# Row-wise Fourier step over half the spectrum, first image loaded in halves, a new order of the steps, and unread products on TensorE

## The edit

- The first image is loaded in two transfers of 256 KB; "split" and "split2" work on halves, and the gram tiles of image 0 wait for the halves one after the other.
- TensorE's list begins with seven products of 512 columns of a constant tile (`fill`, bf16), which nobody reads ("warm"), ahead of gram.0.0; "gap" and "xconv" of image 0 now stand behind gram.0.3 and gram.0.0. Another 21 of them stand between the steps behind energy.0.0 near the end.
- The transform takes rows instead of columns first (another layout of the tables, contiguous runs of 32 in "xproj" and "y"). "s2" makes 208 columns in place of 256, "sq", "pw", "mag" and "msum" work on 80 in place of 128 columns, and "energy" takes 5 products in place of 8, with tables that count the mirrored half.
- "gain" takes 2 instructions of VectorE in place of 4; a factor of 0.2 goes into `unturn`.
- All lists of steps have a new order, and the banks of PSUM are dealt anew.

```diff
+K2H = K2 // 2 + 1
+MH = K2H * M
...
 PE_TEXT = (
-    "gap.0.0@0 xconv.0.0@1 gram.0.0@2 gram.0.1@4 gram.0.2@6 gram.0.3@0 gram.0.4@2 gram.0.5@4 gram.0.6@6 mix.0.0@0 "
-    "gram.0.7@2 mix.0.1 xconv.1.0@4 mix.0.2 gram.1.0@6 mix.0.3 gap.1.0@5 gram.1.1@2 mid.0.0 gram.1.2@6 mid.0.1 "
...
-    "mid.1.1 val1.0.0@2 score.0.6@0 qkproj.1.0@4 score.0.7@6 xconv.2.0@5 val1.1.0@2 score.1.0@0 gap.3.0@6 "
-    "shift1.0.0@7 score.1.1@4 score.1.2@6 gram.2.0@0 scoreT.0.0@4 score.1.3@6 scoreT.0.1@4 score.1.4@2 "
...
-    "energy.0.0@4 selT.0.0@4 region.0.0@4 xproj.3.0@2 coefT.0.0@3 xturn.3.0@2 i1.0.0@3 s1.3.0@2 i2.0.0@3 s2.3.0@2 "
-    "wout.0.0@6 coefT.1.0@3 wout.0.1 i1.1.0@3 energy.1.0@0 i2.1.0@1 wout.1.0@4 coefT.2.0@3 wout.1.1 i1.2.0@2 "
-    "selT.1.0@3 region.1.0@6 i2.2.0@7 wout.2.0@0 coefT.3.0@2 wout.2.1 i1.3.0@3 i2.3.0@4 wout.3.0@6 wout.3.1")
+    "warm.0.0@7 warm.0.1@6 warm.0.2@7 warm.0.3@6 warm.0.4@7 warm.0.5@6 warm.0.6@7 gram.0.0@0 xconv.0.0@2 "
+    "gram.0.1@4 gram.0.2@6 gram.0.3@0 gap.0.0@3 gram.0.4@4 gram.0.5@6 mix.0.0@0 gram.0.6@4 mix.0.1 gram.0.7@2 "
...
+    "score.0.2@6 mix.1.2 score.0.3@4 mix.1.3 score.0.4@0 score.0.5@6 mid.1.0 mid.1.1 score.0.6@4 score.0.7@0 "
+    "gram.2.0@2 val1.1.0@6 qkproj.1.0@4 shift1.0.0@5 val1.0.0@0 xconv.2.0@5 scoreT.0.0@6 score.1.0@2 scoreT.0.1@4 "
...
+    "xturn.2.0@0 nearT.3.1@2 s1.2.0@5 chanT.3.0@4 s2.2.0@5 join.3.0@0 join.3.1 energy.0.0@4 warm.0.7@7 warm.0.8@6 "
+    "warm.0.9@3 warm.0.10@7 warm.0.11@6 warm.0.12@3 warm.0.13@7 warm.0.14@6 warm.0.15@4 warm.0.16@7 warm.0.17@6 "
+    "warm.0.18@3 selT.0.0@4 warm.0.19@7 warm.0.20@6 region.0.0@4 warm.0.21@7 warm.0.22@6 warm.0.23@3 coefT.0.0@4 "
+    "warm.0.24@7 xproj.3.0@6 i1.0.0@7 xturn.3.0@6 coefT.1.0@2 coefT.2.0@3 s1.3.0@0 i2.0.0@1 s2.3.0@0 wout.0.0@4 "
+    "i1.1.0@2 wout.0.1 energy.1.0@6 i2.1.0@7 i1.2.0@1 wout.1.0@2 i2.2.0@0 selT.1.0@7 warm.0.25@1 region.1.0@6 "
+    "wout.1.1 warm.0.26@7 coefT.3.0@1 wout.2.0@4 i1.3.0@0 wout.2.1 i2.3.0@7 warm.0.27@6 wout.3.0@2 wout.3.1")
...
-            sp.dma_start(xin[:, 0, :], x[0]).then_inc(x_in[0], 16)
+            for h in range(2):
+                hc = slice(h * HALF, (h + 1) * HALF)
+                sp.dma_start(xin[:, 0, hc], x[0][:, hc]).then_inc(x_in[0] if h else x_first, 16)
...
                 elif name == "gram":
-                    wait(pe, "xl_ready", b)
+                    if b:
+                        wait(pe, "xl_ready", b - 1)
                     t = begin(step)
                     for h in range(2):
                         ho = slice(h * HALF, (h + 1) * HALF)
+                        if b == 0:
+                            pe.wait_ge(split_0, 2 * (h + 1))
...
-                    x3v = xin[:, b, :].rearrange("p (r j) -> p j r", j=CH)
+                    x3v = xin[:, b, :].rearrange("p (a j w) -> p j a w", j=CH, w=W)
...
-                            last = mm(t[g * G:(g + 1) * G, 0:2 * P], s1[z][:, at:at + G],
-                                      twist[:, g, k * P:(k + 2) * P], k == 0, k == 1, True)
+                            last = mm(t[g * G:(g + 1) * G, 0:P + MH], s1[z][:, at:at + G],
+                                      twist[:, g, k * P:(k + 1) * P + MH], k == 0, k == 1, True)
+                    end(step, last)
+                elif name == "warm":
+                    pe.wait_ge(fill_ready, 1)
+                    t = begin(step)
+                    end(step, mm(t, fill[:, 0:P], fill[:], True, True))
...
-                    for j in range(K2):
+                    for j in range(K2H):
                         last = mm(t[0:len(ims), 0:NBINS + 3], msum[:, ims[0]:ims[-1] + 1, j], bins[:, j, :],
-                                  j == 0, j == K2 - 1)
+                                  j == 0, j == K2H - 1)
...
+            vec.memset(fill[:], 1.0).then_inc(fill_ready, 1)
             for step in DVE_STEPS:
...
                 elif name == "split":
-                    dve.wait_ge(x_in[b], 16)
-                    inc(vec.tensor_copy(xh[:], xin[:, b, :]), "xh_ready", b)
+                    dve.wait_ge(x_in[0] if i else x_first, 16)
+                    vec.tensor_copy(xh[:, hc], xin[:, b, hc]).then_inc(split_0, 1)
...
-                    inc(vec.tensor_scalar(e[:, :, :, 0:nb], tv, 1.0, None, ALU.min), "enh_ready", b)
+                    inc(vec.scalar_tensor_tensor(out=e, in0=tv[:, 0], scalar=1.0, in1=gains[:].to_broadcast([P, K2, nb]),
+                                                 op0=ALU.min, op1=ALU.add), "enh_ready", b)
                     wait(dve, "enh_ready", b)
-                    inc(vec.tensor_tensor(e2_, e[:, 0, :, 0:nb], e[:, 1, :, 0:nb], ALU.add), "gain_chain", b)
-                    wait(dve, "gain_chain", b, 0)
-                    inc(vec.tensor_tensor(g_, e2_, gains[:, :, 1:2].to_broadcast([P, K2, nb]), ALU.mult),
-                        "gain_chain", b)
-                    wait(dve, "gain_chain", b, 1)
-                    inc(vec.tensor_tensor(e2_, g_, gains[:, :, 0:1].to_broadcast([P, K2, nb]), ALU.add), "gain_ready", b)
+                    inc(vec.scalar_tensor_tensor(out=g_, in0=tv[:, 1], scalar=1.0, in1=e, op0=ALU.min, op1=ALU.add),
+                        "gain_ready", b)
```

More of the change, by code:

```diff
@@ L133 @@
            x2_ready=2, e2_ready=2, join_full=2, zneg_ready=2, zexp_ready=2, zelu_ready=2, x3_ready=2,
-           y_full=2, y_ready=2, gain_chain=2)
+           y_full=2, y_ready=2)
 IN_TURNS = """qhi_ready khi_ready low_ready dup_ready v1h_ready v1_ready nmax1_ready sum1_ready log1_ready shf_ready
@@ L151 @@
     s2=lambda i: [("hart_ready", 0)], energy=lambda i: [("es_ready", 0)], selT=lambda i: [("selT_ready", 0)],
-    region=lambda i: [("enh_ready", 0)], coefT=lambda i: [("coefT_ready", 0)], i1=lambda i: [("d_ready", 0)],
+    region=lambda i: [("gain_ready", 0)], coefT=lambda i: [("coefT_ready", 0)], i1=lambda i: [("d_ready", 0)],
     i2=lambda i: [("xe_ready", 0)], wout=lambda i: [("y_ready", 1)])
-ONE_BANK = "gap xconv qkproj asproj chan chanT xproj xturn s1 s2 energy selT region coefT i1 i2 shift1 shift2".split()
+ONE_BANK = "warm gap xconv qkproj asproj chan chanT xproj xturn s1 s2 energy selT region coefT i1 i2 shift1 shift2".split()
 SHARES = dict(mix=("mix", 0), mid=("mix", 0), attH=("attH", 0), attL=("attH", 0), join=("join", 0), wout=("wout", 0))
@@ L216, in conv_seq @@
         unturn = sb("unturn", [P, 2, P])
-        bins = sb("bins", [P, K2, NBINS + 3])
-        gains = sb("gains", [P, K2, 2])
+        bins = sb("bins", [P, K2H, NBINS + 3])
+        gains = sb("gains", [P, K2, 1])
         identb = sb("identb", [P, P], BF16)
@@ L244, in conv_seq @@
         biasb = sb("biasb", [3, 2, P], BF16)
+        fill = sb("fill", [P, HALF], BF16)
         ones = sb("ones", [3, HALF], BF16)
@@ L266, in conv_seq @@
         s1 = two("s1", [P, 2 * P])
-        sq = two("sq", [P, 2 * P])
+        sq = two("sq", [P, 2, MH])
         hart = sb("hart", [P, B, P])
-        power = sb("power", [P, B, P])
+        power = sb("power", [P, B, MH])
         mag = power
-        msum = sb("msum", [P, B, K2])
+        msum = sb("msum", [P, B, K2H])
         es = two("es", [B, NBINS + 3])
@@ L278, in conv_seq @@
         selT = two("selT", [NBINS, B], BF16)
-        enh, enh2, gain = [two(n, [P, k, K2, B]) for n, k in (("enh", 2), ("enh2", 1), ("gain", 1))]
+        enh, gain = two("enh", [P, K2, B]), two("gain", [P, K2, B])
         coef = [m2[:, k * P:(k + 1) * P] for k in (0, 1)]
@@ L292, in conv_seq @@
             xrow_ready a1_ready s1_ready sq_ready hart_ready power_ready mag_ready msum_ready es_ready pick sel_ready selT_ready
-            enh_ready gain_chain gain_ready coef_ready coefT_ready d_ready xe_ready y_full y_ready""".split()
+            enh_ready gain_ready coef_ready coefT_ready d_ready xe_ready y_full y_ready""".split()
         s = {n: [ctx.enter_context(nc.semaphore(f"{n}_{k}")) for k in range(2 if n in IN_TURNS else 1)]
@@ L297, in conv_seq @@
         x_in = [ctx.enter_context(nc.semaphore(f"x_in{b}")) for b in range(B)]
+        split_0, x_first, fill_ready = [
+            ctx.enter_context(nc.semaphore(n)) for n in ("split_0", "x_first", "fill_ready")]
         weights_in, const_in, table_in, region_sem, out_written = [
@@ L353, in begin @@
                 for name, b, i in PRIOR[step]:
+                    if name == "warm":
+                        pe.wait_ge(filled[BANK[name, b, i]], NTH[name, b, i])
+                        continue
                     for sem, at in LAST_READER[name](i):
@@ L381, in _ @@
                     pe.wait_ge(x_in[b], 16)
+                    if b == 0:
+                        pe.wait_ge(x_first, 16)
                     pe.wait_ge(weights_in, 16 * 5)
@@ L702, in _ @@
                     t = take(("s2", b, 0))
-                    inc(go(sq[z][:], t[:, 0:2 * P], ACT.Square), "sq_ready", b)
+                    inc(go(sq[z][:], t[:, 0:2 * P].rearrange("p (k c) -> p k c", k=2)[:, :, 0:MH], ACT.Square),
+                        "sq_ready", b)
                 elif name == "mag":
@@ L811, in _ @@
```

(48 more changed lines are left out.)

## The program it belongs to

```python
# x: (4, 128, 32, 32), n = 1024 positions
# block 0
mm1 = softmax(einsum('bci,bcj->bij', xr, xr))            # "gram"
mm2 = einsum('boi,bij->boj', w_conv @ xr, mm1)           # "xconv", "mix"
x = gap @ mm2 + x                                        # "gap", "mid"
# block 1
attn = softmax(einsum('bci,bcj->bij', q, k))             # "qkproj", "score", "scoreT"
x = gamma[0] * einsum('bcj,bij->bci', v, attn) + x       # "val1", "attH", "attL"
# block 2: softmax over 3 x 3 neighbours ("near") and over neighbouring channels ("chan"),
# then elu and a blend with x ("join", "elu", "zelu", "x3")
# block 3
x_proj = einsum('mc,bchw->bmhw', w_in, x)                # "xproj"
fs = fftshift(fft2(x_proj, norm='ortho'))                # "s1", "s2"
mag_avg = abs(fs).mean(axis=1)                           # "sq", "pw", "mag", "msum"
energy = segment_sum(mag_avg * high_mask, bin_idx, 90)   # "energy"
# two peak angles of the smoothed energy ("pick", "selT"); gain 1.2 within 15 degrees
# of one of them ("region", "gain"), 0.8 at other high frequencies, 1.0 at low ones
x_enh = ifft2(ifftshift(fs * gain), norm='ortho').real   # "coef", "i1", "i2"
out = x + einsum('cm,bmhw->bchw', w_out, x_enh)          # "wout", "y"
```

## The kernel as it stood

| | before |
|---|---|
| time, median of 3 (range) | 300.69 us (299.44 to 301.28) |
| the profiled execution: its own time, its span | 299.84 us, 298.1 us |
| TensorE busy | 270.0 us, 91% of the span, 1483 products |
| VectorE busy | 215.6 us, 72% |
| ScalarE busy | 187.1 us, 63% |
| GpSimd busy | 92.1 us, 31% |
| granted TensorE clock, mean | 0.989 |
| chain that ended last | TensorE 73%, VectorE 9%, GpSimd 6%, ScalarE 5% of the span |

### One profiled run, no edit

The page is one execution under the profiler, slowest core; times in us unless marked ns, Lnnn a source line. Parts: engine busy times, 40 slices in busy tenths (PEclk is TensorE's granted clock), DMA queues, the critical chain, the costliest instruction groups (busy, mean ns, idle before and its releaser), DMA issues.

```text
span 298.1 us, 4383 instructions
## 1 busy us (share of the span) xinstructions
PE 270.0 (91%) x1483; PEld 180.1 (60%) x1483; DVE 215.6 (72%) x326; ACT 187.1 (63%) x355; POOL 92.1 (31%) x102
## 2 busy tenths in 40 slices
PE   1999999996799999999999999889999989894983
PEld 0875455355467867765668556457766758662462
DVE  4185778879799878756468867899999774629273
ACT  1465357878697765737728768799649658282420
POOL 1005004407075358607303010354367742000000
PEclk9999999999799999999999999999999999999899
DMA  7920000101000000000000000000000000000033
GB/s 206 383 95 2 0 0 2 52 0 49 1 3 0 1 0 2 1 0 3 0 2 1 1 0 2 2 0 0 3 0 2 1 1 3 1 3 0 2 141 141
DMA packets 4375, 8.27 MB, mean 28 GB/s; under 512 B 1102, under 2 KB 1870, under 8 KB 4354
## 3 DMA queue, kind: packets, MB, share of 16 engines
q1 hardware_dynamic: 4354, 8.00, 7.9%
HBM read 5.83 MB, written 2.10 MB: 27 GB/s over the span
## 4 chain that ended last, share of the span: by engine, by line
PE 73%; DVE 9%; POOL 6%; ACT 5%; issue 4%; DMA 2%; SPq 1%; DVEq 0%; POOLq 0%; ACTq 0%
PE psum L349 71%; POOL e1h L1026 3%; ACT e L663 2%; POOL ks L1019 1%; ACT psum L654 1%; DVE nmax L859 1%; DMA qs<-row 1%; DVE e1l L875 1%; POOL qs L1016 1%; DMA ident<-in_ident_in 1%; DVE xin L906 1%; DVE shf L864 1%; SPq L321 1%; DVE zz L901 0%; DVE ks L849 0%
## 5 line engine op out<-in xcount | busy, mean ns | idle before, releaser
L1026 POOL CAST e1h<-e 128x1024 fp32r<-128x1024 f32 x32 | 43.9, 1373 | 40.2 <-ACT e L663 33.9
L825 DVE TENSOR_REDUCE nmax<-psum 128x1 f32<-128x1024 f32 x32 | 38.8, 1219 | 15.8 <-PE psum L349 15.2
L634 ACT ACTIVATE e<-psum,nmax 128x1024 f32<-128x1024 f32 x32 | 35.6, 1114 | 16.6 <-DVE nmax L825 7.6
L663 ACT ACTIVATE e<-psum 128x1024 f32<-128x1024 f32 x32 | 32.7, 1026 | 19.9 <-PE psum L349 13.7
L875 DVE TENSOR_TENSOR e1l<-e,e1h 128x1024 fp32r<-128x1024 f32 x32 | 40.0, 1260 | 6.7 <-POOL e1h L1026 6.6
L859 DVE TENSOR_REDUCE nmax<-psum 128x1 f32<-128x1024 f32 x32 | 38.5, 1218 | 5.8 <-PE psum L349 5.6
L654 ACT ACTIVATE psum<-psum,nmax 128x1024 f32<-128x1024 f32 x32 | 34.8, 1088 | 7.6 <-DVE nmax L859 7.0
L349 PE MATMUL psum<-ks,qs 96*128 96x512 f32 (+2 forms) x96 | 28.7, 392 | 3.1 <-ACT e L663 1.0
L349 PE MATMUL psum<-e,v0n 128*64 128x512 f32 x128 | 30.9, 604 | 0.0
L349 PE MATMUL psum<-qs,ks 96*128 96x512 f32 (+2 forms) x96 | 28.4, 382 | 1.8 <-DMA qs<-row 1.0
L349 PE MATMUL psum<-xh 128*128 128x512 f32 x64 | 28.3, 442 | 0.3 <-ACT psum L654 0.2
(11 more groups left out here) (174 smaller groups left out, 490.7 us busy)
## 6 DMA issues: line engine op xcount, KB each, us to landing
xin<-in_x SPq DMA_DIRECT2D x4, 512.0 KB, 5.6
out<-xin SPq DMA_DIRECT2D x8, 256.0 KB, 2.1
twist<-in_twist_in SPq DMA_DIRECT2D x1, 768.0 KB, 7.3
zz<-in_region_in SPq DMA_DIRECT2D x2, 360.0 KB, 3.6
untwist<-in_untwist_in SPq DMA_DIRECT2D x1, 512.0 KB, 7.7
bins<-in_bins_in SPq DMA_DIRECT2D x1, 372.0 KB, 7.5
zz<-in_near_in SPq DMA_DIRECT2D x1, 288.0 KB, 4.4
rw<-in_rows_w SPq DMA_DIRECT2D x1, 256.0 KB, 3.1
```

What stands on the lines that cost most here:

```text
L634: inc(go(e0[:, E0_AT[b, i], :], t[:, :], ACT.Exp, bias=nmax0[z][:, i:i + 1], accum_out=sum0[z][:, i:i + 1]), "e0_ready", b)
L663: inc(go(e1[:, E1_AT[b, i], :], t[:, :], ACT.Exp), "e1_ready", b)
L825: inc(vec.tensor_reduce(nmax0[z][:, i:i + 1], t[:, :], AX.X, ALU.max, negate=True), "nmax0_ready", b)
L1026: done(gp.tensor_copy(e1h[:, EH_AT[b, i], :], e1[:, E1_AT[b, i], :]), "e1h_ready", b, i)
```

## A guess before measuring

The prediction took TensorE to set the pace at the start; gains of 4.3 (start), 1.1 (clock), 1.5 (shorter steps) and 1 us (order) sum to 7.9 us, making 292.8 us, range 288.8 to 297.2 us.

## On the chip

The edit saved 3.4% of the run time.

| | before | after |
|---|---|---|
| time, median (range), 4 executions each | 300.99 us (299.44 to 301.39) | 290.45 us (290.31 to 290.69) |
| ratio to before, 95% interval | | 0.966 (0.9624 to 0.9696) |
| profiled execution: its time, its span | 299.84 us, 298.1 us | 290.33 us, 288.5 us |
| TensorE busy | 270.0 us, 91% | 272.3 us, 94% |
| granted TensorE clock, mean | 0.989 | 0.991 |

The kernel is 10.5 us faster; its span in the profile is 9.6 us shorter. TensorE is busy for 2.3 us more: the 28 unread products alone take 8.9 us of it, which is more than the half spectrum and the faster start take away.

What follows compares the result with a forecast made beforehand.

Steps and rivals of the forecast that it cites:

- TensorE sets the pace at the start: Start of the kernel: the chain of waits runs through TensorE's products alone from 6.47 to 36.57 us.
- A start 1.2 us earlier: First image: with half-size splits gram.0.0 starts near 5 us, so useful work begins 1.2 us earlier.
- 2 us from slow products: First gram products: some nine slow 512-column products take 0.24 us less each, 2 us.
- 2 us from xconv and gap at the fast pace: Start of the first image: xconv and gap take half their 4.4 us, 2 us gained.
- 0.7 us for VectorE: Gram tiles at the start: VectorE, almost idle there before, now limits them and takes back perhaps 0.7 us.
- The unread products bring the fast pace: Start: seven unread products run while data is on its way; TensorE should reach its fast pace during gram.0.0.
- The load in halves: First image's load: half an image should land about 1 us before the whole one, recorded at 4.24 us.
- The clock behind the first search: 1.1 us: Search for the peaks: unread products keep TensorE busy; most of 1.4 us returns, less about 0.3 us.
- Shorter steps of the Fourier block: 1.5 us: The two search chains: shorter energy, s2, gain and msum give about 1.5 us.
- The new order: 1 us, with 3 us either way: Open term: gram.2.0 ahead of the second image's scores fills some TensorE idle from 60 to 100 us; 1 us gained.

## Review

### Why the prediction was right, and which terms were off

The prediction was 292.8 us, a gain of 7.9 us from three sources: 4.3 us at the start, 2.6 us at the search for the peaks (1.1 us of clock, 1.5 us of shorter steps) and 1 us from the order. The kernel took 290.45 us against 300.99 us. The main cause of the outcome is the start: TensorE begins its gram products of the first image at 4.6 us instead of 10.5 us. With gap and xconv of the first image put back ahead of those products and the seven unread products left out, the kernel took 295.60 us against 300.46 us (ratio 0.9841, where the changed kernel has 0.966). That is 5.4 us of the 10.2 us by the ratios. The two moves at the start work together (ratio to the kernel before as measured beside each, 95% interval):

| gap and xconv of the first image | seven unread products | none |
|---|---|---|
| behind gram products | 0.966 (0.9624 to 0.9696) | 0.9761 (0.9723 to 0.9799) |
| ahead of them, as before | 0.9837 (0.9808 to 0.9865) | 0.9841 (0.9816 to 0.9866) |

The new place alone is worth 0.8%, about 2.4 us, and the unread products add 1.0%, about 3.0 us, to it; with gap and xconv ahead they are worth nothing that can be told from noise.

The traces divide the whole as follows (us; each from one profiled execution). The marks are the first product of the fourth gram tile of the second image ("gram.1.3") and the two copies of the energies, `es`, with which the searches for the peaks of images 0 to 2 (group 0) and of image 3 (group 1) begin; "end" is from the second copy to the end of the span:

| kernel | start to gram.1.3 | to `es`, group 0 | to `es`, group 1 | end | span |
|---|---|---|---|---|---|
| before | 40.8 | 228.8 | 14.6 | 13.9 | 298.1 |
| only the new Fourier step | 40.9 | 227.7 | 15.6 | 13.8 | 298.0 |
| all but the new order | 35.9 | 228.1 | 12.7 | 14.1 | 290.8 |
| changed kernel | 35.4 | 227.4 | 12.8 | 12.9 | 288.5 |
| ... without unread products at the start | 35.8 | 229.0 | 12.8 | 13.9 | 291.5 |
| ... without unread products near the end | 35.1 | 227.9 | 14.9 | 13.0 | 290.9 |
| ... gap and xconv first | 38.0 | 227.7 | 12.8 | 12.9 | 291.4 |
| ... gap and xconv first, none at the start | 41.3 | 227.2 | 12.7 | 14.0 | 295.3 |

The span of the changed kernel is 9.6 us shorter: 5.4 us of it up to gram.1.3, 1.4 us up to the first search, 1.8 us between the searches and 1.0 us at the end. The last two rows come from the fastest and the slowest of five executions each, so the 3.3 us between them at the start overstate what the unread products do there.

- **TensorE sets the pace at the start, so a gain there moves everything.** Right. The stretch from gram.1.3 to the first search takes 227 to 229 us in every kernel, whether it begins at 35 or at 41 us.
- **A start 1.2 us earlier, 2 us from slow products, 2 us from xconv and gap at the fast pace, less 0.7 us for VectorE: 4.3 us.** The mechanism was right and the sum too small, with errors that partly cancel; measured were 5.4 us. The terms as written add up to 4.5 us. Useful work starts 1.9 us earlier (4.61 against 6.47 us). gap and xconv take 1.9 us less from start to start (2.1 against 4.1 us). The slow gram products gave back only 1.1 us in this execution: the first ten took 4.4 us before, and in the changed kernel the first six still took 2.4 us, where 0.23 us each would be the fast pace. The forecast had priced each at the 0.24 us by which the recorded durations differ, but from start to start it is 0.20 us, and it had taken all of them as fast. VectorE took nothing back: TensorE holds the chain that ended last without a break from 1.45 to 34.49 us. The other 0.5 us is a wait of TensorE for ScalarE at 37.2 us (0.46 us) that the changed kernel does not have there.
- **The unread products bring the fast pace.** Only half right, and this is where the account of the prediction was weakest: it gave the new place of gap and xconv no share of its own. In the profile without the seven unread products the pace rose in xconv, before 9.2 us, and gram.1.3 came only 0.4 us later than in the changed kernel. The ratios say 3.0 us, and so do the profiled spans (291.5 against 288.5 us): the other 2.6 us lie in the middle (1.6 us) and in the last transfers (1.0 us), and their cause was not found. gap and xconv need weights that land at 6.5 us or later, the gram products only the first image. In the kernel before the gram products behind 4 us of gap and xconv were still slow for another 4 us, and with both moves taken back for 5 us. With gap and xconv first and the seven unread products ahead of them, the profiled execution had the fast pace at 6.6 us and lost it again in xconv, behind 2 us of waiting for weights.
- **The load in halves.** The prediction counts it in the earlier start, and no run takes it alone. The first half can be split from 3.41 us on, the whole image could from 4.24 us on. An estimate from the rows: with the splits of the kernel before back to back (0.69 and 1.22 us) the first gram product could start at about 6.1 us, so the halves are worth up to 1.5 us. With gap and xconv ahead they could bring nothing, since those wait for the weights until 6.5 us or later.
- **The clock behind the first search: 1.1 us.** Right in kind, too small. With the 21 products near the end taken out, the clock stands at 0.52 from 268 to 275 us and the stretch between the two searches takes 14.9 instead of 12.8 us: 2.1 us, and 1.9 us by the ratios (0.9723 against 0.966). The forecast took the 3.5 us of half clock of one profile as the measure; here it lasted some 7 us, and in the kernel with only the new Fourier step nearly 10 us.
- **Shorter steps of the Fourier block: 1.5 us.** Over-sized for what they do alone. The kernel with only these took 299.84 us against 300.49 us (ratio 0.9976, interval 0.9949 to 1.0004): in the profiles 1.1 us gained ahead of the first search, 1.0 us lost behind it, where the half clock was longer. In the kernels that keep the clock up this stretch is 12.7 to 12.8 us long.
- **The new order: 1 us, with 3 us either way.** About 1.5 us by the ratios (0.9711 without it, 0.966 with it), and their intervals overlap; by the traces, 1.2 us of it lie behind the second search. The prediction looked for it between 60 and 100 us. There the idle time did fall from 4.2 to 2.1 us and the clock rose from 0.96 to 1.00, yet the whole stretch up to the first search is only 0.7 us shorter than with the old order. The clock of 0.97 from 150 to 200 us is no answer to that: it belongs to an execution of 290.33 us with a mean clock of 0.991, and another with 0.996 took 290.31 us. Where the gain of 60 to 100 us went is not shown. That the forecast came near here is partly luck.

The Trainium skill, "TensorE: Matmul & The Clock Gate", section "Part 1: The HAM clock gate", says that TensorE's default state is the slow one, that activity releases it, and that the moment differs between executions of one kernel. By that rule the worth of unread products ahead of the data depends on that moment. The traces agree: with the same seven unread products the fast pace came by 4.5, at 4.9 and at 6.5 us in three profiles.

### What to carry to other kernels

Look at what TensorE does first: put the steps that need only the first transfer ahead of those that wait for small late weights. Here that was worth 2.4 us by itself and 5.3 us with unread products at the head of the list; the same unread products ahead of a wait for weights were worth nothing. Fill an idle stretch of TensorE with unread products only where dependent work of it follows soon, and check with the granted clock behind the gap that there is something to win; here 21 products, 18 of them in and just behind a stretch of 3 us of idle time, were worth 2 us. Behind such a gap a saving on the chain may not show in the time while the clock is at half, so judge the two together. And look at the times of all executions before reading a trace: two of the profiles here are of the fastest and of the slowest of five.

### What had not been expected of the hardware

- gap and xconv, 4 us of back-to-back float32 products of 128 and 64 columns with a weight load for each, did not end the slow pace in three profiles: the 512-column products behind them still took 0.63 us instead of 0.39 us on record, until 14.5 us in the kernel before, 14.6 us in the one with only the new Fourier step, and 16.3 us in the one with both moves at the start taken back. Six 512-column products from 4.6 us on, with xconv behind them and no unread products ahead, had the fast pace by 9.2 us.
- The mean granted clock of a profile doesn't tell of the slow pace at the start: the window from 8 to 16 us of the kernel before reads 1.00 while its products ran at half pace until 14.5 us:

```profile
8.00:16.00 8.00, 8.00 (x29) 6.89 (x29) 1.63 (x2) 4.73 (x7) 0.00 (x0) 1.00 1.02 387
```

- The half clock behind the first search lasted 3.5 us in the profile of the kernel before, some 7 us in that of the changed kernel without the 21 unread products, and nearly 10 us in that of the kernel before with only the new Fourier step. Whether kernel or execution decides is not shown: the mean granted clock of the kernel before was 0.989 in six executions and 0.968 or 0.974 in seven.
